# Every eighth gather tile of every eighth edge group is fetched by SyncE, row by row

## The diff under test

The last tile of every eighth group, 24 tiles in each layer, is no longer gathered by GpSimd. Their source indices are kept in a row of their own on one partition. In each group SyncE loads 16 of these indices to registers and issues 16 DMAs of one key-value row each, so that the 128 rows of a tile are spread over eight groups; two buffers take the tiles in turn. VectorE multiplies that tile by two operations of its own. SyncE's and VectorE's loops are unrolled to four passes, and SyncE reads the first targets of a pass's four groups in one call, without a check of their bounds. Shown is the core of the diff; the new declarations of semaphores and the counts of the waits on the loaded indices are left out.

```diff
 LAST_TILES = -(-E // P) - (GROUPS - 1) * TILES
 assert 0 < LAST_TILES <= TILES
 IDX_AHEAD = RING
+TILE_EVERY = 8
+SP_TILES = GROUPS // TILE_EVERY
+SP_ROWS = P // TILE_EVERY
+QUADS = ITERS // 4
+assert ITERS == 4 * QUADS + 1 and SP_TILES == 2 * QUADS and TILE_EVERY == 2 * RING
 PIECES = ((0, 3), (3, 6), (6, 8))
...
         rel = sb("rel", [P, GROUPS + 2, TILES])
         carry_rel = sb("carry_rel", [P, GROUPS + 1])
 
+        sp_all = sb("sp_all", [1, SP_TILES * P], I32)
+        sp_kv = sb("sp_kv", [P, 2, 2 * D])
         src_slot = sb("src_slot", [P, RING, TILES], I32)
         kv = sb("kv", [P, RING, TILES, 2 * D])
         attr = sb("attr", [2 * D, RING, GE // 2])
...
             def attr_group(g):
                 return edge_attr_t[bass.ds(g, 1)].rearrange("a h f e -> (a h f) e")
 
-            def load_group(l, i, s):
-
-                n = l * GROUPS + 4 * i + s
-                sp.wait_ge(edge_projected, done(n - RING))
-                sp.dma_start(attr[:, s, :], attr_group(4 * i + s)).then_inc(attr_loaded[s], 16)
-                first = sp.value_load(base_all[0:1, bass.ds(4 * i + s, 1)], min_val=0, max_val=NP_ - 1)
-                sp.wait_ge(query_spread, done(n - 2))
-                sp.dma_start(q_win[:, s % 2, :], q_table[l][bass.ds(first, WIN), :]).then_inc(q_win_loaded[s % 2], 16)
+            def fetch_rows(l, t, j, s, first_quad, last_quad):
+
+                ahead = 4 * j + s + 1
+                tile, part = divmod(ahead, TILE_EVERY)
+                parts = (0, part) if first_quad and ahead == 1 else (part,)
+                if last_quad and tile == 2:
+                    return
+                k = 2 * t + tile
+                if part == 0 and (tile == 2 or not first_quad):
+                    sp.wait_ge(msg_ready, done(l * GROUPS + TILE_EVERY * (k - 2) + TILE_EVERY - 1))
+                    sp.sem_inc(sp_passed, 1)
+                for c in parts:
+                    _, rows = nc.values_load_multi_w_load_instructions(
+                        sp_all[0:1, bass.ds(k * P + c * SP_ROWS, SP_ROWS)],
+                        engines=[mybir.EngineType.SP], min_val=0, max_val=NP_ - 1,
+                        skip_runtime_bounds_check_because="an edge's source is a node, so below N")
+                    for r, row in enumerate(rows):
+                        p = c * SP_ROWS + r
+                        sp.dma_start(sp_kv[p:p + 1, tile % 2, :], kv_table[l][bass.ds(row, 1), :])\
+                            .then_inc(sp_kv_fetched[tile % 2], 16)
+
+            def load_pass(l, t, j, first_quad=False, last_quad=False, fetch=True):
+
+                i = 4 * t + j
+                _, firsts = nc.values_load_multi_w_load_instructions(
+                    base_all[0:1, bass.ds(RING * i, RING)], engines=[mybir.EngineType.SP], min_val=0, max_val=NP_ - 1,
+                    skip_runtime_bounds_check_because="a group's first target is a node, so below N")
+                for s in range(RING):
+                    n = l * GROUPS + 4 * i + s
+                    sp.wait_ge(edge_projected, done(n - RING))
+                    sp.dma_start(attr[:, s, :], attr_group(4 * i + s)).then_inc(attr_loaded[s], 16)
+                    sp.wait_ge(query_spread, done(n - 2))
+                    sp.dma_start(q_win[:, s % 2, :], q_table[l][bass.ds(firsts[s], WIN), :]).then_inc(q_win_loaded[s % 2], 16)
+                    if s == 0 and not (first_quad and j < LAG):
+                        load_nsum(l, i - LAG, l * GROUPS + 4 * i - 2)
+                    if fetch:
+                        fetch_rows(l, t, j, s, first_quad, last_quad)
 
             def load_nsum(l, j, written, w=PAIR):
                 if written is not None:
...
                 sp.wait_ge(attn_ready, done(l * ITEMS + j - 1))
                 sp.dma_start(nsum[:, 0:w], window_rows(sums[l], j * PAIR, w)).then_inc(nsum_loaded, 16)
 
-            def wait_q_table(l):
+            def wait_tables(l):
                 if l == 0:
-                    for stored in c_q_stored:
+                    for stored in (*c_q_stored, *c_kv_stored):
                         sp.wait_ge(stored, 16 * (CHUNKS + 1))
                 else:
                     sp.wait_ge(q_stored, 16 * (l * ITEMS + 1))
+                    sp.wait_ge(kv_stored, 16 * (l * ITEMS + 1))
 
             sp.wait_ge(flag_ready, 1)
             bad = sp.value_load(flag[0:1, 0:1], min_val=0, max_val=P)
             with sp.If(bad < 1):
                 for l in range(L):
-                    wait_q_table(l)
-                    for i in range(LAG):
-                        for s in range(RING):
-                            load_group(l, i, s)
-                        if i == 0:
+                    wait_tables(l)
+                    for j in range(4):
+                        load_pass(l, 0, j, first_quad=True)
+                        if j == 0:
                             zero_sums(l)
-                    with sp.Fori(LAG, ITERS) as i:
-                        for s in range(RING):
-                            load_group(l, i, s)
-                            if s == 0:
-                                load_nsum(l, i - LAG, l * GROUPS + 4 * i - 2)
+                    with sp.Fori(1, QUADS - 1) as t:
+                        for j in range(4):
+                            load_pass(l, t, j)
+                    for j in range(4):
+                        load_pass(l, QUADS - 1, j, last_quad=True)
+                    load_pass(l, QUADS, 0, fetch=False)
                     load_nsum(l, LAST, (l + 1) * GROUPS, QUAD)
             with sp.Else():
                 for l in range(L):
...
                     with pool.Fori(0, (ITERS - 1) // GATHER_PASSES) as trip:
                         for k in range(GATHER_PASSES * RING):
-                            gather_group(l * GROUPS + GATHER_PASSES * RING * trip + k, k % RING)
+                            gather_group(l * GROUPS + GATHER_PASSES * RING * trip + k, k % RING,
+                                         TILES - int(k % TILE_EVERY == TILE_EVERY - 1))
                     for s in range(RING - 1):
                         gather_group((l + 1) * GROUPS - RING + s, s)
...
                 v.tensor_scalar(carry_onehot[:, s % RING, :], iota_ps[0:WIN], carry_rel[0:WIN, bass.ds(g, 1)], None,
                                 ALU.is_equal).then_inc(carry_onehot_built, 1)
 
-            def use_keys(l, i, s, n, last_pass):
-
-                lacking = (TILES - LAST_TILES) * (l + int(last_pass)) if s == RING - 1 else 0
-                dve.wait_ge(kv_gathered[s], 16 * (TILES * (l * ITERS + i + 1) - lacking))
+            def use_keys(l, t, j, s, n, last_pass):
+
+                by_sp = j % 2 == 1 and s == RING - 1
+                tail = s == RING - 1
+                a_quad = 4 * TILES - 2 * int(tail)
+                a_layer = QUADS * a_quad + (LAST_TILES if tail else TILES)
+                so_far = TILES * (j + 1) - ((j + 1) // 2 + (TILES - LAST_TILES) * int(last_pass)) * int(tail)
+                mine = TILES - int(by_sp)
+                dve.wait_ge(kv_gathered[s], 16 * (l * a_layer + so_far) + 16 * a_quad * t)
                 dve.wait_ge(edge_projected, done(n))
-                v.tensor_tensor(prod[:], kv[:, s, :, 0:D], e_bank[:], ALU.mult).then_inc(key_used, 1)
+                last = v.tensor_tensor(prod[:, 0:mine], kv[:, s, 0:mine, 0:D], e_bank[:, 0:mine], ALU.mult)
+                if by_sp:
+                    dve.wait_ge(sp_kv_fetched[j // 2], 16 * P * (l * QUADS + t + 1))
+                    last = v.tensor_tensor(prod[:, mine], sp_kv[:, j // 2, 0:D], e_bank[:, mine], ALU.mult)
+                last.then_inc(key_used, 1)
 
             def use_queries(n):
                 dve.wait_ge(query_spread, done(n))
...
                 v.tensor_scalar(clip[:], logit[:], -5.0 * DH ** 0.5, 5.0 * DH ** 0.5, ALU.max, ALU.min)\
                     .then_inc(clip_ready, 1)
 
-            def messages(s, n):
+            def messages(j, s, n):
+                by_sp = j % 2 == 1 and s == RING - 1
                 dve.wait_ge(score_ready, done(n))
+                if by_sp:
+                    v.tensor_tensor(msg[:, s % 2, TILES - 1, 0:D].rearrange("p (h d) -> p h d", h=H),
+                                    sp_kv[:, j // 2, D:2 * D].rearrange("p (h d) -> p h d", h=H),
+                                    msg[:, s % 2, TILES - 1, D:SW].unsqueeze(2).to_broadcast([P, H, DH]), ALU.mult)
                 for t0, t1 in PIECES:
+                    t1 = min(t1, TILES - int(by_sp))
                     last = v.tensor_tensor(msg[:, s % 2, t0:t1, 0:D].rearrange("p t (h d) -> p t h d", h=H),
                                            kv[:, s, t0:t1, D:2 * D].rearrange("p t (h d) -> p t h d", h=H),
                                            msg[:, s % 2, t0:t1, D:SW].unsqueeze(3).to_broadcast([P, t1 - t0, H, DH]),
...
     src = np.zeros(EP, np.int32)
     src[:E] = get("src")
     src = src.reshape(EDGE_TILES, P).T
```

(31 more changed lines are left out.)

## What the kernel has to compute

```python
h = jnp.maximum(_layernorm(x, axis=-1), 0.0)
for l in range(L):
    Qh = (h @ wq).reshape(n, H, DH)
    Kh = (h @ wk).reshape(n, H, DH)
    Vh = (h @ wv).reshape(n, H, DH)
    Eh = (edge_attr @ we).reshape(-1, H, DH)
    s = jnp.sum(Kh[src] * Qh[dst] * Eh, axis=-1, keepdims=True) / np.sqrt(DH)
    score = jnp.exp(jnp.clip(s, -5.0, 5.0))
    msg = Vh[src] * score
    wV = jax.ops.segment_sum(msg, dst, num_segments=n)
    Z = jax.ops.segment_sum(score, dst, num_segments=n)
    h_attn = (wV / (Z + 1e-06)).reshape(n, D)
    h1 = layer_norm(h + (h_attn @ wo + bo), g1, be1)
    ffn = jax.nn.relu(h1 @ w1 + b1) @ w2 + b2
    h = layer_norm(h1 + ffn, g2, be2)
out = x + h
```

## The kernel as it stood

| what | value |
|---|---|
| time, median of 3 runs | 4133.85 us (4132.61 to 4135.43) |
| the profiled execution: time / span | 4139.78 us / 4137.9 us |
| busy: GpSimd (POOL) | 2985.3 us, 72% |
| busy: TensorE matmul (PE) | 2627.3 us, 63% |
| busy: VectorE (DVE) | 2503.6 us, 61% |
| busy: ScalarE (ACT) | 1008.5 us, 24% |
| mean granted clock of TensorE | 0.687 |
| moved by DMA | 374.33 MB, mean 90 GB/s |

### One profiled run, no edit

How to read it: one execution, slowest core, us unless ns; L and a number is a source line. 1 busy time by engine, 2 the same in 40 slices (tenths; PEclk the granted TensorE clock), 3 DMA queues, 4 the chain that set the end, 5 groups by cost and what they waited for, 6 DMA issues and landing times.

```text
span 4137.9 us, 86114 instructions
## 1 busy us (share of the span) xinstructions
PE 2627.3 (63%) x24555; PEld 2456.7 (59%) x24555; DVE 2503.6 (61%) x8830; ACT 1008.5 (24%) x2034; POOL 2985.3 (72%) x3139
## 2 busy tenths in 40 slices
PE   5566767676766666666745656566666666565655
PEld 3565666565656566666635556565656556565654
DVE  7366666666666666666644665666666566656655
ACT  4122222222222222222212222222222222222221
POOL 1777777777777777777737777777777777777773
PEclk8667675767676766676657676766666676767666
DMA  6333333333333333333333333333333333333331
GB/s 177 118 91 87 93 87 95 90 90 91 89 93 86 95 90 90 90 91 93 83 93 83 89 83 90 88 86 89 84 89 83 90 88 86 87 85 89 83 92 44
DMA packets 322162, 374.33 MB, mean 90 GB/s; under 512 B 188513, under 2 KB 220386, under 8 KB 321986
## 3 DMA queue, kind: packets, MB, share of 16 engines
q0 software_dynamic: 100032, 205.07, 18.3%
q1 hardware_dynamic: 150914, 145.68, 12.7%
q10 hardware_dynamic: 71168, 23.01, 2.2%
HBM read 332.18 MB, written 41.28 MB: 90 GB/s over the span
## 4 chain that ended last, share of the span: by engine, by line
POOL 72%; issue 23%; DVE 2%; PE 1%; POOLq 1%; ACT 0%; DMA 0%; DVEq 0%; ACTq 0%
POOL kv L462 72%; POOLq L460 0%; POOLq L458 0%; PE e_bank L615 0%; PE hid_bank L536 0%; DVE c_h L944 0%; PE q_bank L615 0%; DMA kv<-kv_table,src_slot 0%; DVE rstd L921 0%; DVE ssq L920 0%; PE acc_bank L596 0%; DVE ssq L918 0%; PE e_bank L541 0%; PE no_bank L523 0%; PE hid_bank L615 0%
## 5 line engine op out<-in xcount | busy, mean ns | idle before, releaser
L462 POOL DMA_INDIRECT kv<-kv_table,src_slot x3126 | 2981.4, 954 | 1100.2 <-issue 1009.6
L575 PE MATMUL e_bank<-we_sb,attr 128*128 128x128 f32 x3136 | 761.9, 420 | 1409.0 <-DVE prod L1129 1399.3
L575 PEld LDWEIGHTS e_bank<-we_sb,attr 128*128 128x128 f32 x3136 | 660.9, 311 | 1463.8 <-issue 1453.4
L1129 DVE TENSOR_TENSOR prod<-kv,e_bank 128x512 f32<-128x512 f32 x392 | 269.4, 687 | 1285.0 <-DMA kv<-kv_table,src_slot 1285.0
L596 PE MATMUL acc_bank<-msg,onehot_f 128*80 128x68 f32 x6272 | 824.9, 317 | 1.4 <-ACT onehot_f L753 1.4
L596 PEld LDWEIGHTS acc_bank<-msg,onehot_f 128*80 128x80 f32 x6272 | 798.7, 232 | 1.7 <-ACT onehot_f L753 1.7
L747 ACT ACTIVATE msg<-clip 128x32 f32<-128x32 f32 x392 | 89.9, 229 | 1752.8 <-DVE clip L1144 1752.8
L585 PEld LDWEIGHTS q_bank<-q_win,onehot_t 80*128 80x128 bf16 x9408 | 413.6, 113 | 55.6 <-issue 55.4
L585 PE MATMUL q_bank<-q_win,onehot_t 80*128 80x64 bf16 x9408 | 435.7, 213 | 0.0
L742 ACT COPY onehot_t<-t_bank 80x1024 bf16<-80x1024 bf16 x393 | 394.4, 1004 | 142.7 <-PE t_bank L568 103.0
L753 ACT CAST onehot_f<-onehot 128x640 f32<-128x640 bf16 x392 | 284.1, 725 | 426.4 <-issue 405.8
(11 more groups left out here) (131 smaller groups left out, 2344.8 us busy)
## 6 DMA issues: line engine op xcount, KB each, us to landing
attr<-in_edge_attr_t SPq DMA_DIRECT2D x392, 256.0 KB, 2.8
kv<-kv_table,src_slot POOLq DMA_INDIRECT x3126
q_win<-q_table SPq DMA_DIRECT2D x392, 30.0 KB
sums<-carry ACTq DMA_DIRECT2D x392, 21.2 KB
sums<-zeros SPq DMA_DIRECT2D x8, 850.0 KB, 6.8
nsum<-sums SPq DMA_DIRECT2D x94, 68.0 KB, 2.2
kv_table<-kvq ACTq DMA_DIRECT2D x47, 128.0 KB
q_table<-q_split ACTq DMA_DIRECT2D x47, 96.0 KB
```

What stands on the lines that cost most here:

```text
L462: nc.gpsimd.indirect_dma_start(out=kv[:, s, t, :], out_offset=None, in_=kv_table[l][:, :], in_offset=bass.IndirectOffsetOnAxis(ap=src_slot ...
L575: last = pe.matmul(e_bank[:, t::TILES // 2, :], attr[:, s, t * P:(t + 1) * P], we_sb[:, l, :], start=True, stop=True)
L1129: v.tensor_tensor(prod[:], kv[:, s, :, 0:D], e_bank[:], ALU.mult).then_inc(key_used, 1)
```

## Measured

Run time went down by 1.5%.

The changed kernel takes 4073.31 us (median of 4 runs, 4071.61 to 4075.43) against 4134.15 us; the ratio is 0.9853 with a 95% interval of 0.9841 to 0.9866, so it is faster by 60.8 us. The profiled execution took 4071.61 us, its span is 4069.7 us.

The account below looks back on a forecast made before the run. GpSimd's gathers in the edge loop were taken to bound the kernel, with SyncE narrowly fitting below: 4134 - 60 = 4074, plus 2 us for slower layer starts, gives 4076 us, range 4066 to 4410 us.

Parts of the forecast that it names:

- GpSimd's 48 gathers: GpSimd's edge loop: 24 gathers fewer in each layer, 48 of 3126, about 1.25 us each, gain about 60 us.
- a slower start of the layers: Start of each layer: 2 us added to 4074 us, giving 4076 us.
- a row with its share of the index load: SyncE's group: about 8.2 us of the new 9.9 us group left for 16 rows, 0.51 us each.
- SyncE's old work in a group: SyncE's loads of edge attributes, query windows and sums: estimated 1.5 to 1.9 us a group, at most 2.8 us.
- The issue of a row: SyncE's row transfers: 0.34 us to issue each, within the 0.51 us available for a row.
- the 0.1 us for addressing: SyncE's row transfers: about 0.1 us of addressing for each row, beside its issue and share of the index load.
- The prediction's rival: SyncE: a row costs 0.56 us, its group 10.7 us, making SyncE the limit at about 4400 us; chance of slower 0.42.
- The merged, unchecked load of the bases: SyncE's loop: the four base loads of a pass become one; loads of a register had shown 0.88 us.
- two groups of lead: SyncE's waits for buffers and written sums leave it two groups of lead, so rows are fetched early enough.

## Review

### Why the prediction was right

**The gain is GpSimd's 48 gathers and nothing else.** The forecast was 4134 - 48 x 1.25 = 4074 us, called 4076 with a slower start of the layers; 4073.3 us were measured. With all eight tiles gathered again and everything else of the change left in, the kernel was back at 4138.95 us against 4138.46 of the kernel before; with the gathers left out and SyncE's rows left out too, it took 4078.6 us, 0.9857 of the kernel before on the same chip, against 0.9853 with the rows. GpSimd issues a gather every 1.25 us through both layers; in the changed kernel the only gaps of more than 0.6 us between two gathers are one of 0.72 us near the start and one of 56.5 us between the layers (56.8 before). So each gather that goes is worth its full 1.25 us.

**SyncE's work fits, narrowly.** The prediction allowed 0.51 us for a row with its share of the index load, and 1.5 to 1.9 us for SyncE's old work in a group (attributes, query window, sums). In the trace after, 16 rows take 6.45 us and their indices 1.44, so 0.49 us a row, and the old work is about 9.80 - 7.89 = 1.9 us, with the gaps at the end of a pass and of a trip of the loop in it. Both terms lie at the edge of what was allowed: SyncE needs 9.80 us of a 9.88 us group. That the sum came out so well is in part luck, for its pieces did not. The issue of a row took 0.228 us where 0.34 was allowed; the 0.1 us for addressing had no row behind it, and from the end of one row's issue to the next 0.17 us passed. And at the end of each trip of the unrolled loop, every 16 groups, SyncE stops for 3.4 to 3.8 us where the end of a pass within the trip takes 0.9. These 2.7 us more are 0.17 us a group, twice the 0.08 us that were left, and stand in no term of the prediction.

One more row in a group made SyncE the limit and cost 38 us. Loading each group's first target by itself and with the check of its bounds, as before the change, cost 115 us (from 0.9853 to 1.0131 of the time before, 4138 us). The prediction's rival was a row of 0.56 us and a slower kernel; a row took 0.49. It was near all the same: with the seventeenth row a group took 10.12 us and the kernel 0.9944 of the time before, with the checked loads 10.29 us and 1.0131. So rows dearer by 0.02 to 0.03 us each would have used up the gain (an estimate: 0.32 and 0.49 us over the 9.80, divided by 16), and the rival deserved its large chance. The merged, unchecked load of the bases is a condition of the gain and was rightly counted among the prediction's terms.

**The lead was read wrongly, without harm.** The prediction said that the waits for buffers and written sums would leave SyncE two groups of lead. It keeps little: its two long waits fell from 3024 to 173 us, and in the changed kernel TensorE waited 600.9 us in 171 groups for edge attributes where it had waited 9.6 us in two, as these lines of TensorE's waits show, first of the kernel before and then of the changed one:

```profile
PE e_bank L575 <- DVE prod L1129: 1399.3, 388, 10.7
...
PE e_bank L575 <- DMA attr<-in_edge_attr_t: 9.6, 2, 7.5
```

```profile
PE e_bank L615 <- DVE prod L1174: 655.5, 203, 6.9
PE e_bank L615 <- DMA attr<-in_edge_attr_t: 600.9, 171, 12.3
```

That costs nothing, since TensorE waited at that place anyway: before it was VectorE, itself waiting for GpSimd, that released it (1399.3 us). With SyncE's rows left out, TensorE waited 11.1 us for attributes again, and the time was the same (0.9857 and 0.9853 of the time before). What bridges SyncE's late start in each layer, 32 rows ahead of the second group, is, by GpSimd's gaps, the ring of four gathered groups. In the first layer GpSimd lost 0.4 us in one gap of 0.72 where 0.30 is usual, and in the second layer it lost nothing that its gaps show; so the 2 us allowed for the start (named for each layer, but added once) were not spent either.

### What to carry to other kernels

When one engine issues without a pause, its work can go to an idle engine at a much worse price: a tile costs SyncE 128 x 0.40 = 51 us and GpSimd 1.25 us, and still the move pays, as long as the receiver's whole period, waits left out, stays below the other's. Work out that period from the timeline, with index loads and loop ends in it, and look for cheap time on the receiver (here one merged load without a check for four groups, worth 0.49 us a group). The busy chain may not show how near the next limit is: it still named GpSimd at 69% when SyncE was 1% away.

### What the hardware showed that was not expected

- A row of 512 bytes is issued in 0.228 us on SyncE, with a register move of 0.029 us before it, where the larger loads took 0.32 to 0.41; from the start of one row to the next pass 0.40 us.
- Sixteen indices came from SBUF into registers in less than 1.44 us, at most 0.09 us each. The Trainium skill (Runtime: NRT & Kernel Launch, section Instruction fetch mechanics) puts a register load of the runtime's, which the page describes as one from HBM, at about 200 ns, even in bulk. The loads here took less than half of the 3.2 us that 16 would take by that figure (an estimate).
- At the end of a trip of the unrolled loop SyncE stops: from the last row at 1519.97 us to the next attribute issue at 1523.61 us are 3.6 us, against 0.2 between groups of a pass and 0.9 at the end of a pass within the trip (1561.35 to 1562.22). With the rows and their index loads left out, which makes the body of the loop that much shorter, the stop was 1.2 us (1503.20 to 1504.40), against 0.7 to 0.9 at the ends of the other passes. The packets of the instruction queue q14 rose from 26 (0.21 MB) to 374 (3.06 MB), and without the rows to 166 (1.36 MB), VectorE's unrolled loop being there in both. The Trainium skill (Runtime: NRT & Kernel Launch, section Instruction fetch mechanics) says that a taken branch to code outside the fetched window waits for a fetch. The two traces agree with that; that the stop is such a fetch is not shown.
- The Trainium skill (GPSIMD Engine Reference, section Key points) calls GpSimd the only option for indirect and gather DMAs. For the indirect instruction no run here tried another engine. But 6144 scattered rows, the work of 48 gathers, went by plain transfers with addresses in SyncE's registers, and with these transfers left out the time was the same (0.9857 and 0.9853 of the time before). So for a gather put together of single rows the measurement decides.
